# All sums and differences of int8 blocks on VectorE instead of GpSimd, with VectorE's order per round laid out anew

**Trace summary.** How to read it: one execution, slowest core, us unless ns; L and a number is a source line. 1 busy time by engine, 2 the same in 40 slices (tenths; PEclk the granted TensorE clock), 3 DMA queues, 4 the chain that set the end, 5 groups by cost and what they waited for, 6 DMA issues and landing times.

```text
span 3563.6 us, 80552 instructions; the slowest of 8 cores (3537.1 to 3563.6 us)
## 1 busy us (share of the span) xinstructions
PE 3180.4 (89%) x28416; PEld 2195.6 (62%) x28416; DVE 2310.3 (65%) x3839; ACT 969.7 (27%) x1986; POOL 1004.4 (28%) x871
## 2 busy tenths in 40 slices
PE   5999999999999999999999999994787875778776
PEld 5975665656656566466565665652476664667655
DVE  4745555555556655566555555568878877778776
ACT  4633333333333332333333333221111211112111
POOL 2212222222221222222221000215445436454430
PEclk8999999999999999999999999997888897899988
DMA  9578898989978989989898876895634555445545
GB/s 246 182 120 150 149 145 141 151 151 150 148 140 142 157 150 146 146 135 149 152 149 139 127 113 110 174 214 108 142 109 148 175 186 178 136 148 187 157 143 163
DMA packets 874662, 539.11 MB, mean 151 GB/s; under 512 B 675616, under 2 KB 743200, under 8 KB 874272
## 3 DMA queue, kind: packets, MB, share of 16 engines
q1 hardware_dynamic: 794656, 336.79, 47.8%
q0 software_dynamic: 72704, 184.59, 25.0%
q10 hardware_dynamic: 6912, 12.59, 1.2%
HBM read 324.04 MB, written 83.89 MB: 114 GB/s over the span
## 4 chain that ended last, share of the span: by engine, by line
PE 64%; DVE 16%; DMA 13%; issue 4%; SPq 2%; ACT 1%; DVEq 0%; POOL 0%; ACTq 0%; POOLq 0%
PE pj_ps L776 30%; PE pj_ps L772 11%; PE s_ps L804 6%; PE o_ps L825 6%; DMA pt_big<-p_big 4%; DMA out<-xst 4%; DMA ast<-s_at 3%; DVE ast L1230 3%; PE pj_ps L882 3%; DVE xst L1233 3%; DVE ast L1205 3%; DVE xst L1217 2%; PE s_ps L882 2%; PE pj_ps L781 2%; DVE ngm L1143 2%
## 5 line engine op out<-in xcount | busy, mean ns | idle before, releaser
L776 PE MATMUL pj_ps<-xT,W 128*128 128x512 bf16 x5760 | 1305.2, 380 | 0.0
L776 PEld LDWEIGHTS pj_ps<-xT,W 128*128 128x128 bf16 x5760 | 560.4, 98 | 641.6 <-issue 4.4
L1143 DVE TENSOR_REDUCE ngm<-s_ps 128x1 f32<-128x128 f32 (+15 forms) x512 | 661.2, 1291 | 54.9 <-DVE s_ps L1141 3.1
L1167 DVE SCALAR_TENSOR_TENSOR at_st<-o_ps,rcp,bvt 128x128 f32<-128x128 f32 x512 | 179.0, 350 | 567.1 <-PE o_ps L825 556.6
L977 ACT ACTIVATE p_big<-s_ps,ngm 128x1024 bf16<-128x1024 f32 (+7 forms) x256 | 189.7, 741 | 1201.2 <-DVE ngm L1143 1178.5
L772 PEld LDWEIGHTS pj_ps<-W,xT 128*128 128x128 bf16 x7680 | 437.5, 98 | 19.7
L772 PE MATMUL pj_ps<-W,xT 128*128 128x128 bf16 x7680 | 448.4, 219 | 0.0
L508 POOL DMA_DIRECT2D W<-wqkv x256 | 139.9, 551 | 934.7 <-PE s_ps L804 920.7
L804 PE MATMUL s_ps<-kT,qT 128*128 128x512 bf16 (+3 forms) x1200 | 299.6, 347 | 10.8 <-ACT p_big L977 10.5
L970 ACT ACTIVATE p_sm<-s_ps,ngm 128x128 bf16<-128x128 f32 (+7 forms) x256 | 189.7, 741 | 411.3 <-DVE ngm L1143 394.1
L983 ACT ACTIVATE p_big<-s_ps,ngm 128x1024 bf16<-128x1024 f32 x256 | 283.4, 1107 | 26.0 <-DMA pt_big<-p_big 25.8
(11 more groups left out here) (117 smaller groups left out, 3653.3 us busy)
## 6 DMA issues: line engine op xcount, KB each, us to landing
W<-wqkv POOLq DMA_DIRECT2D x256, 256.0 KB, 5.0
bs<-wf POOLq DMA_DIRECT2D x112, 512.0 KB, 5.8
x_pc<-x SPq DMA_DIRECT2D x64, 512.0 KB, 9.5
s_at<-at_st SPq DMA_DIRECT2D x512, 64.0 KB, 3.8
xp<-x POOLq DMA_DIRECT2D x128, 256.0 KB, 3.9
xst<-x SPq DMA_DIRECT2D x104, 256.0 KB, 3.2
ast<-s_at SPq DMA_DIRECT2D x104, 256.0 KB, 4.0
out<-xst SPq DMA_DIRECT2D x104, 256.0 KB, 3.4
```

The costliest lines, as they stand in the source:

```text
L776: ins = pe.matmul(ps[:], W[:, w, k, :], xT[:, 4 * tc:4 * tc + 4, k, :], start=(k == 0), stop=(k == NK - 1))
L1143: v.reduce_max(ngm[:, n % 4:n % 4 + 1], s_ps[:, base:base + nl], AXX, negate=True).then_inc(mx_done, 1)
L1167: v.scalar_tensor_tensor(at_st[n % 3][:], o_ps[n % 2][:, 0:128], rcp[:, n % 4:n % 4 + 1], bvt[g % 2][:], ALU.mult, ALU.add).then_inc(o_don ...
```

**Timings so far.**

| What | Value |
| --- | --- |
| Time, median of 3 executions | 3579.84 us (lowest 3578.26) |
| Profiled execution: time, span of its slowest core | 3565.2 us, 3563.6 us |
| Busy share of the span: TensorE, VectorE, ScalarE, GpSimd | 89%, 65%, 27%, 28% |
| TensorE's share of the chain of work that ended last | 64% |
| VectorE's share of that chain | 16% |
| First matmul of round 0 | starts at 2546.0 us; the rounds reach to the end of the span |
| Conversion, 2450 to 2500 us | TensorE busy 17.6 of 50.0 us; one gap of 37.9 us |
| Start of round 0, 2550 to 2600 us | TensorE busy 19.4 of 50.0 us; one gap of 24.8 us |
| One add_out on VectorE, undisturbed | 0.68, 0.75 and 0.69 us |
| GpSimd, one sum of 128x4096 bf16 (make_z, make_d4, make_d3) | 8.1, 8.3, 8.0 us |
| Mean of the third instruction of add_out | 1900 ns |

**Task.**

```python
xn = _layernorm(x, axis=-1)
x = x + _L0_attn_ref(xn, Wq, bq, Wk, bk, Wv, bv) + _L0_ffn_ref(xn, w_int8, weight_scale, matmul_out_scale)

def _L0_ffn_ref(x, w_int8, weight_scale, matmul_out_scale):
    xf = x.astype(jnp.float32)
    x_scales = jnp.max(jnp.abs(xf), axis=-1, keepdims=True) / 127.0
    x_int8 = jnp.clip(jnp.round(xf / x_scales), -128, 127).astype(jnp.int8)
    ...
    y = jnp.einsum('mk,nk->mn', x_int8.reshape(-1, K), w_int8, preferred_element_type=jnp.int32).astype(jnp.float32)
    y = (y * matmul_out_scale[0]).astype(jnp.float16)
    out = y * weight_scale * x_scales_h[:, :, None]
```

**Change tried.** GpSimd keeps all loads and forms no sum after the attention. VectorE forms s1, s2, z and d4 of round 0 between the conversion slots, and all other sums inside the rounds. Its order within a round is new: add_out(r-1, 0) and (r-1, 1), d3, the in-place sum of U, add_out 2, folds p1 and p2, add_out 3, folds p7, add_out 4 and 5, z of the next round, folds p3, d4 of the next round, the in-place sum of V, folds p5, add_out 6, folds p6, add_out 7. The functions removed from GpSimd's section are the same as those added to VectorE's but for the engine, and are shown only once where that is enough.

```diff
@@ -556,30 +556,6 @@
                                  in_=wf[nb].rearrange("p (j k m) -> p j k m", j=4, k=NK)
                                  [:, 2 * nh + j, 16 * kh:16 * kh + 16, :]).then_inc(sem, 16)
 
-            def make_z(r):
-                gp.wait_ge(bx_ld, 32 * (r + 1))
...
@@ -648,29 +624,14 @@
             load_b(0, "X", 0, 0, bx_ld)
             load_b(0, "Y", 1, 1, by_ld)
             load_b(0, "U", 1, 0, bu_ld)
-            for p in range(4):
-                gp.wait_ge(xq_ld[2 * p], 64)
-                gp.wait_ge(xq_ld[2 * p + 1], 64)
-                gp.tensor_tensor(flat(ex1[p][:]), flat(a_left(2 * p)), flat(a_right(2 * p + 1)),
-                                 ALU.add).then_inc(s1_done, 1)
-            make_z(0)
-            make_d4(0)
-            for p in range(4):
-                gp.tensor_tensor(flat(ex2[p][:]), flat(a_left(2 * p + 1)), flat(a_right(2 * p + 1)),
-                                 ALU.add).then_inc(s2_done, 1)
             gp.wait_ge(pj_done, FFN0 + N_CONV)
             load_b(0, "V", 0, 1, bv2_ld)
             load_b(1, "X", 0, 0, bx_ld)
-            for p in range(4):
-                make_s5(0, p)
             for r in range(N_R):
                 u = 28 * r
                 if r == 0:
                     gp.wait_ge(pv_done, N_ITEMS)
                     load_b(1, "Y", 1, 1, by_ld)
-                    make_d3(0)
-                    for p in range(4):
-                        make_s6(0, p)
                 else:
                     gp.wait_ge(un_done, u)
                     gp.wait_ge(d3_done, r)
@@ -680,15 +641,6 @@
                     if r + 1 < N_R:
                         load_b(r + 1, "X", 0, 0, bx_ld)
                         load_b(r + 1, "Y", 1, 1, by_ld)
-                    make_d3(r)
-                    if r == FIRST_G1:
-                        gp.wait_ge(a11_ld, 64)
-                        gp.wait_ge(a12_ld, 64)
-                        for p in range(4):
-                            make_s5(1, p)
-                        gp.wait_ge(a21_ld, 64)
-                        for p in range(4):
-                            make_s6(1, p)
                 if r == FIRST_G1 - 1:
                     gp.wait_ge(un_done, u + 4)
                     for p in range(4):
@@ -697,13 +649,10 @@
                     gp.wait_ge(un_done, u + 12)
                     gp.wait_ge(d4_done, r + 1)
                     load_b(r + 1, "U", 1, 0, bu_ld)
-                    gp.wait_ge(un_done, u + 16)
                     if r == FIRST_G1 - 1:
+                        gp.wait_ge(un_done, u + 16)
                         for p in range(4):
                             load_a(p, 0, 1, a12_ld)
-                    make_z(r + 1)
-                    make_d4(r + 1)
-                    if r == FIRST_G1 - 1:
                         gp.wait_ge(un_done, u + 20)
                         for p in range(4):
                             load_a(p, 0, 0, a11_ld)
@@ -1207,6 +1156,43 @@
                 v.wait_ge(f_done, f + 1)
                 v.tensor_tensor(xs_[:], xs_[:], as_[:], ALU.add).then_inc(r_done, 1)
 
+            def make_z(r):
+                v.wait_ge(bx_ld, 32 * (r + 1))
...
+
+            def make_s1(g, p):
+                v.tensor_tensor(flat(ex1[p][:]), flat(a_left(2 * p)), flat(a_right(2 * p + 1)),
+                                ALU.add).then_inc(s1_done, 1)
+
+            def make_s2(g, p):
+                v.tensor_tensor(flat(ex2[p][:]), flat(a_left(2 * p + 1)), flat(a_right(2 * p + 1)),
+                                ALU.add).then_inc(s2_done, 1)
+
+            def make_s7(g, p):
+                v.wait_ge(s5_done, 4 * g + p + 1)
+                v.tensor_tensor(flat(a_right(2 * p)), flat(a_right(2 * p)), flat(a_right(2 * p + 1)),
+                                ALU.subtract).then_inc(s7_done, 1)
+
+            def make_s5(g, p):
+                v.tensor_tensor(flat(ex5[p][:]), flat(a_left(2 * p)), flat(a_right(2 * p)),
+                                 ALU.add).then_inc(s5_done, 1)
+
+            def make_s6(g, p):
+                v.wait_ge(s2_done, 4 * g + p + 1)
+                v.tensor_tensor(flat(a_left(2 * p + 1)), flat(a_left(2 * p + 1)), flat(a_left(2 * p)),
+                                 ALU.subtract).then_inc(s6_done, 1)
+
             def add_strips(f):
                 i = (f - N_CONV) % 8
                 if f >= N_OUT - 8:
@@ -1305,68 +1291,96 @@
                         absmax(t, c)
                     if hh == 0 and FFN0 + 1 <= S <= N_SLOTS:
                         add_ffn(S - 1 - FFN0)
+                    if hh == 1 and FFN0 + 8 <= S < FFN0 + 12:
+                        p = S - FFN0 - 8
+                        v.wait_ge(xq_ld[2 * p], 64)
+                        v.wait_ge(xq_ld[2 * p + 1], 64)
+                        make_s1(0, p)
+                        make_s2(0, p)
+                    if hh == 1 and S == FFN0 + 12:
+                        make_z(0)
+                    if hh == 1 and S == FFN0 + 13:
+                        make_d4(0)
+            v.wait_ge(pj_done, FFN0 + N_CONV)
             for r in range(N_R):
                 g = ROUNDS[r][0]
                 u = 28 * r
+                first = r == FIRST_G1
                 last = r == N_R - 1
-                if r == FIRST_G1:
+
+                if first:
                     v.wait_ge(a11_ld, 64)
                     v.wait_ge(a22_ld, 64)
                     v.wait_ge(un_done, u - 20)
                     for p in range(4):
-                        v.tensor_tensor(flat(ex1[p][:]), flat(a_left(2 * p)), flat(a_right(2 * p + 1)),
-                                        ALU.add).then_inc(s1_done, 1)
+                        make_s1(1, p)
                 if r >= 1:
+                    add_out(r - 1, 0)
                     add_out(r - 1, 1)
-                    add_out(r - 1, 2)
+                make_d3(r)
+
                 v.wait_ge(un_done, u + 4)
                 v.wait_ge(z_done, r + 1)
                 v.wait_ge(d4_done, r + 1)
                 v.tensor_tensor(b_flat(r, "U"), b_flat(r, "U"), b_flat(r, "Z"), ALU.add).then_inc(t7u_done, 1)
-                if r == FIRST_G1:
+                if first:
                     v.wait_ge(a21_ld, 64)
                     v.wait_ge(un_done, u - 16)
                     for p in range(4):
-                        v.tensor_tensor(flat(ex2[p][:]), flat(a_left(2 * p + 1)), flat(a_right(2 * p + 1)),
-                                        ALU.add).then_inc(s2_done, 1)
-                if r == 0 or r == FIRST_G1:
+                        make_s2(1, p)
+                    v.wait_ge(a12_ld, 64)
+                    v.wait_ge(un_done, u - 4)
+                if first or r == 0:
                     for p in range(4):
-                        v.wait_ge(s5_done, 4 * g + p + 1)
-                        v.tensor_tensor(flat(a_right(2 * p)), flat(a_right(2 * p)), flat(a_right(2 * p + 1)),
-                                        ALU.subtract).then_inc(s7_done, 1)
+                        make_s5(g, p)
+                    for p in range(4):
+                        make_s7(g, p)
+                if r >= 1:
+                    add_out(r - 1, 2)
+
                 for p in range(4):
                     fold_p1(r, p)
                     fold_p2(r, p)
                 if r >= 1:
                     add_out(r - 1, 3)
-                    add_out(r - 1, 4)
+
                 for p in range(4):
                     fold_p7(r, p)
                 if r >= 1:
+                    add_out(r - 1, 4)
                     add_out(r - 1, 5)
-                    add_out(r - 1, 6)
+
+                if first or r == 0:
+                    for p in range(4):
+                        make_s6(g, p)
+                if not last:
+                    v.wait_ge(un_done, u + 16)
+                    make_z(r + 1)
                 for p in range(4):
                     fold_p3(r, p)
+                if not last:
+                    make_d4(r + 1)
+
                 v.wait_ge(un_done, u + 20)
                 v.wait_ge(d3_done, r + 1)
                 v.tensor_tensor(b_flat(r, "V"), b_flat(r, "V"), b_flat(r, "Z"), ALU.add).then_inc(t6v_done, 1)
-                if r >= 1 and not last:
-                    fold_p5(r, 0)
-                    add_out(r - 1, 7)
-                    for p in range(1, 4):
-                        fold_p5(r, p)
-                elif not last:
+                if not last:
                     for p in range(4):
                         fold_p5(r, p)
-                if not last:
+                    if r >= 1:
+                        add_out(r - 1, 6)
+
                     for p in range(4):
                         fold_p6(r, p)
-                    add_out(r, 0)
+                    if r >= 1:
+                        add_out(r - 1, 7)
             r = N_R - 1
             fold_p5(r, 0)
+            fold_p5(r, 1)
+            add_out(r - 1, 6)
+            fold_p5(r, 2)
+            fold_p5(r, 3)
             add_out(r - 1, 7)
```

(16 more changed lines are left out.)

**Predicted.** VectorE was taken to hold up TensorE, which has the work that can't be shortened. Gains of 261 us in the rounds plus 40 from conversion, less 15 for round 6, made 286: about 3290 us, from 3215 to 3380.

**Effect.** Change in run time: -5.5%.

The kernel after takes 3382.9 us, the median of 3 executions (3377.8 to 3386.9), against 3579.8 us before: 197 us less, a ratio of 0.9451 with a 95% interval of 0.9420 to 0.9481. The profiled execution took 3377.8 us, with a span of 3376.3 us on its slowest core. Medians are taken over all executions; in a few, of any kernel, the cores of one die ran at a lower granted clock and took several per cent longer, and the ratios are of the other executions alone.

A forecast was written before the change was run, and what follows sets the result against it.

The forecast's parts named there:

- main cause: In the rounds, each GpSimd sum holds VectorE: an addition takes 9.09 us instead of 0.69 during a 7.99 us sum.
- All of the rounds' excess over TensorE's own pace: 14 rounds at TensorE's undisturbed pace take 684 us against about 1017: 333 us is all they can give.
- The conversion with its gap of 37.9 us: Ahead of the rounds: conversion and its gap give some 40 us more.
- the wait ahead of the seventh stage: Between fourth stage's end and seventh's start, TensorE was to wait 2 to 3 us each round.
- VectorE's work in those 14 us: Fourth stage's end to seventh's start: two additions, z, four folds, d4, sum of V, 13 us without strip waits.
- The clock's part: Behind the gap ahead of the seventh stage, TensorE loses another 2 us a round to a slower clock.
- Round 6: Its 20 further sums of 1.2 us each give some 15 us of the gain back.
- The strongest way to the other side: Two strip buffer pairs, not GpSimd, pace VectorE: 20 us a round, time about 3570 us; no separate chance given.

**Why the prediction was wrong in size.**

The prediction was 286 us less, 3290 us; measured were 197 us less, 3382.9 us. The main cause of these 197 us was forecast rightly: in the kernel before, GpSimd's sums stopped VectorE's additions for their whole length, and without them no addition is stretched (the longest third instruction of an addition took 9.09 us before and 0.695 us after). With only the sums moved to VectorE and the additions left in their old order the kernel took 3391.9 us, 4.8% less than before; with only the additions reordered and the sums left on GpSimd it took 3566.5 us, a ratio of 1.0015. The worst case stands ahead of the rounds. VectorE, TensorE and then GpSimd in the kernel before:

```profile
2428.40 48.58 DVE L1205 SCALAR_TENSOR_TENSOR ast<-y,xs_all,ws_row 128x512 f32<-128x512 f16 x1
```

```profile
2482.42 0.37 PE L804 MATMUL s_ps<-kT,qX 128*128 128x256 bf16 x1 [37.92 <-ACT p_big L977]
```

```profile
2428.62 16.10 POOL L654 TENSOR_TENSOR ex<-xT 128x2048 bf16<-128x2048 bf16 x4
2444.65 7.93 POOL L562 TENSOR_TENSOR bs<-bs,bs 128x4096 bf16<-128x4096 bf16 x1
2452.51 7.93 POOL L566 TENSOR_TENSOR bs<-bs,bs 128x4096 bf16<-128x4096 bf16 x1
2460.38 16.04 POOL L659 TENSOR_TENSOR ex<-xT 128x2048 bf16<-128x2048 bf16 x4
```

One scaled product on VectorE, 0.75 us when undisturbed, lasted 48.6 us while GpSimd made ten sums one behind the other, until 2476.4 us. TensorE stood 37.9 us, until 2482.4 us, since ScalarE's next exponentials had to wait for VectorE. The Trainium skill, SBUF — State Buffer, section "SBUF: two separate sides", gives a reason: VectorE's second pair of ports is shared with GpSimd under an exclusive lock, which an instruction of VectorE with two inputs in SBUF and one of GpSimd that reads SBUF hold for their whole length, and the loser is blocked fully. The trace agrees in this wait, in the 9.09 us beside a sum of 7.99 us in the rounds, and in those folds that have one input in an accumulator bank, none of which was ever stretched.

In the rounds TensorE got the gain back from other waits than the one that the prediction looked at. Its waits for the folds p7, which stand behind stretched additions, fell from 78.5 us to none; a wait of 24.8 us at the start of round 0 is gone; the waits for sums of token blocks fell from 32.7 to 12.8 us and those for the sum of U from 21.2 to 11.0; and its busy time fell by 28 us at a higher granted clock. The wait for the sum of V was 87.3 us before and 89.5 us after.

Point by point:

- All of the rounds' excess over TensorE's own pace was put at 333 us (1017 less 684). That bound held: with no strip loads at all the rounds took 732 us.
- The conversion with its gap of 37.9 us was to give 40 us. It gave 34.9 us. The gap is gone; the waits for the attention's transposes, 7.0 and 5.8 us before, were 13.1 and 6.8 us.
- The step that failed is the wait ahead of the seventh stage, put at 2 to 3 us a round with "13 us without any wait for a strip". The sum of V came 6.9 us late on average (89.5 us in 13 rounds), where it had come 6.2 us late before (87.3 us in 14); the held additions are gone from there, but z, d4 (4.6 us together) and longer waits for strips have taken their place. The prediction counted VectorE's work in those 14 us, and rightly: in the round whose seventh stage began at 2784.4 us the work took some 13 us. But it gave the strips no time, although the trace before showed 141.8 us of waits for them. They did not vanish with GpSimd's sums but grew to 191.6 us. The likely reason, which no run tested by itself, is that VectorE, no longer held, reaches the additions earlier and stands before the load. In that round two such waits, of 2.40 and 2.83 us, are most of TensorE's 6.49 us; that the folds p7 ended some 2 us after the fourth stage is the rest. Without strip loads the kernel took 3243.1 us, TensorE waited for the sum of V in one round only, and VectorE's work was the same 575 us; so it was the strips, not VectorE's load. Against 13 waits of 2.5 us this term is 57 us too small.
- The end was left out of the sum. After the last matmul (3351.6 us) the last tiles take another 24.7 us until the span ends; in the kernel before they took 17.0 us, inside the 1017. A round at 54 us times 14 has no such part.
- The clock's part was near: TensorE's 720 us busy against 684 leave 36 us or less for slow matmuls, where 28 had been forecast.
- Round 6 was given 15 us for its extra sums. It waited 12.8 us for a sum of token blocks and 12.5 us for the sum of V, some 19 us more than the 5.9 us of an ordinary round. Round 5 beside it, in which the token blocks are loaded, waited 6.9 us for the sum of U and 12.2 us for that of V, some 13 us more.

Together the rounds took 865 us and not the 771 that the prediction comes to with round 6's 15: 684 us are TensorE's own pace, 36 the slow matmuls, 120 the waits (89.5 for the sum of V, 11.0 for that of U, 12.8 for token blocks, 6.8 for the attention's transpose) and 25 the end. The prediction had 684, 28, some 50 and nothing, and 9 us of rounding. The waits are thus 70 of the 94 us and the end is 25; the 8 us more of slow matmuls and the 9 us of rounding nearly cancel.

The strongest way to the other side, that the two pairs of strip buffers would pace VectorE, was thus the right mechanism, at about half of its price of 20 us a round: without strip loads the rounds took 732 us instead of 865, 9.5 us less for each of the 14. Why the strips are late has two parts. A buffer's next load waits until its store has landed, and SyncE stood 387.4 us in all before such loads. SyncE's queue in the kernel after, where VectorE's wait for a strip was longest:

```profile
2797.02 0.34 SPq L442 DMA_DIRECT2D out<-xst  x1
2804.81 0.33 SPq L436 DMA_DIRECT2D xst<-x  x1
2805.20 0.62 SPq L437 DMA_DIRECT2D ast<-s_at  x1
```

```profile
2814.82 0.69 DVE L1203 TENSOR_TENSOR xst<-xst,ast 128x512 f32<-128x512 f32 x1 [15.62 <-DMA ast<-s_at]
```

The load of 2804.81 had to wait until a store, issued at 2797.02, had landed, 7.8 us later; the attention's part of the strip, issued at 2805.20, landed some 9.6 us after that, and VectorE, in the last row, waited 15.62 us. GpSimd had issued four weight loads from 2794.7 us on and four of token blocks from 2801.6 us on. With the weight loads cut to a sixteenth the kernel took 3303.1 us, 60 us less by the ratios to the kernel before and 80 us less by the times, and VectorE's wait for strips fell from 191.6 to 119.5 us; what is left is the chain of load, addition, store and next load over two buffer pairs, and the remaining traffic. The two were not told apart further. The Trainium skill, DMA: Bandwidth & Descriptors, section "Issuing engines are not separate DMA queues", says that transfers started by SyncE and GpSimd run on the same 16 DMA engines and interleave. The runs agree: with the weight loads cut the median time to landing of a strip's store went from 3.9 to 2.9 us.

**What to carry to other kernels.**

When an engine is held by another, look in the trace for its instructions that last several times their median and end with the other's; moving the other's work costs its own price (here 42 instructions of 2.28 us, and the sums of token blocks) and gives back the stretch as far as other engines waited for it. Before counting that gain, list what else the freed engine waits for: each of those waits comes earlier and can grow (here from 141.8 to 191.6 us for the strips). Count the deadline path of each stage with its DMA waits, and put waits that can be late behind the work that has a deadline. With one addition moved behind the sum of V the kernel took 3340.8 us instead of 3382.9, but half of the waits came back at the next deadline (80 us less for the sum of V, 40 us more for that of U), since the strips' own pace did not change: VectorE waited 194.0 us for them, against 191.6.

**What the runs showed of the hardware.**

A blocked VectorE instruction was not let in between GpSimd's: it lasted 48.6 us across ten of them (16.10, 7.93, 7.93 and 16.04 us in the four rows above, with no gap between them).

The instruction that starts first in the trace can lose too: in the kernel with only the additions reordered, one addition started at 2822.78 us, 0.5 us before GpSimd's sum, and still ended 0.6 us after it. The Trainium skill, SBUF — State Buffer, section "SBUF: two separate sides", gives the lock to whichever starts first; by the recorded starts the later one had it here. How a recorded start stands to the moment at which the lock is taken, no run here shows.

What was held is a matter of the inputs. Two folds of the kernel before over all rounds, the first (p7, two of its four) with an input in an accumulator bank, the second (p3) with both inputs in SBUF (ns, least, median and greatest):

```profile
L1258 DVE TENSOR_TENSOR acc<-acc,s_ps x28: 405/408/422, 2606.1 to 3519.9; 128x256 f32<-128x256 f32 x28
```

```profile
L1244 DVE TENSOR_TENSOR acc<-acc,acc x56: 411/418/8134, 2613.6 to 3534.4; 128x256 f32<-128x256 f32 x56
```

GpSimd was busy 458 of these 1018 us, yet none of the folds that read an accumulator bank took more than 423 ns.
